# Recall stage: three waits of the ninth block row split per head and per bank, and values' products put ahead of the turns of the third group

## The diff under test

It does four things. The eight-block products of the ninth row get a semaphore of their own, `mains`. VectorE's first reduction of that row waits for `mains` of both heads, and only its reduction of the ninth block for `scored`. ScalarE's exponents of the eight blocks of head a wait for that head's maximum, and only those of the ninth block (the bank that both heads share) for the maxima of both. And in step 9 of each pair TensorE's loop calls `attend(8)` and its `count` slot before `flip(9)`.

```diff
@@ score, t == 8
-                    product(0, *parts[1])
-                    product(1, *parts[1])
+                    for a in range(2):
+                        product(a, *parts[1]).then_inc(mains, 1)
@@ TensorE's loop over the steps
                 now, ago = flip_of(step), flip_of(step - 1)
-                if now is not None:
+                values_first = step % NF == LAST_OF_TWO + 1
+                if now is not None and not values_first:
                     flip(step, *now)
                 if ago is not None:
                     attend(step - 1, *ago)
                     if (step - 1) % NF in COUNT_AT:
                         count((step - 1) // NF * len(COUNT_AT) + COUNT_AT.index((step - 1) % NF))
+                if now is not None and values_first:
+                    flip(step, *now)
@@ exps
-                act.wait_ge(maxed, 2 * e + (2 if t == 8 else a + 1))
+                act.wait_ge(maxed, 2 * e + a + 1)
...
                     if n == 9:
+                        act.wait_ge(maxed, 2 * e + 2)
                         last = part(1, P[:, a, at + 8 * TP:at + 9 * TP], psX[0:TP, a * TP:(a + 1) * TP])
@@ maxima
-                dve.wait_ge(scored, 2 * e + (2 if t == 8 else a + 1))
+                if t == 8:
+                    dve.wait_ge(mains, 2 * p + 2)
+                else:
+                    dve.wait_ge(scored, 2 * e + a + 1)
...
                     nc.vector.tensor_reduce(nm2[:, a, 0:1], psS[a][0:TP, :, 0:half * TP], op=ALU.max, axis=AX.XY).then_inc(twoed, 1)
+                    dve.wait_ge(scored, 2 * e + 2)
                     nc.vector.tensor_reduce(nm2[:, a, 1:2], psX[0:TP, a * TP:(a + 1) * TP], op=ALU.max, axis=AX.X).then_inc(twoed, 1)
```

More of the change, by code:

```diff
@@ L1405, in recall_stage @@
             s.sem(n) for n in ("pv", "out_copied", "y_mm", "added", "totalled", "inverted"))
-        ninth = s.sem("ninth_first")
+        ninth, mains = s.sem("ninth_first"), s.sem("eight_scored")
         key_in, estep = s.sem("edge_key_in"), s.sem("edge_step")
@@ L1432, in recall_stage @@
         FIRST_STEP, LAST_STEP = -9, PAIRS * NF + 4
-        LAST_OF = {2: 0, 8: 1, 17: 2}
+        LAST_OF_TWO = 8
+        LAST_OF = {2: 0, LAST_OF_TWO: 1, 17: 2}
         PROJ = 2 * TP
```

## The program it belongs to

```python
sim = jnp.einsum('bihd,bjhd->bhij', q, k)
neg = -jnp.finfo(sim.dtype).max
causal = jnp.tril(jnp.ones((n, n), dtype=bool))
sim = jnp.where(causal, sim, neg)
attn = jax.nn.softmax(sim, axis=-1)
out = jnp.einsum('bhij,bjhd->bhid', attn, v)
out = out.transpose(0, 2, 1, 3).reshape(b, n, HEADS * DIM)
return out @ Wo
```

## Baseline

| | us |
|---|---|
| median of 3 runs | 5373.61 |
| the profiled execution, its time | 5349.95 |
| its span, first to last instruction | 5348.3 |
| TensorE matmul busy | 4425.6 (83%) |
| VectorE busy | 3542.8 (66%) |
| ScalarE busy | 2162.4 (40%) |
| mean granted TensorE clock | 0.898 |

### Profiler output for the unedited kernel

How to read it: one execution, slowest core, us unless ns; L and a number is a source line. 1 busy time by engine, 2 the same in 40 slices (tenths; PEclk the granted TensorE clock), 3 DMA queues, 4 the chain that set the end, 5 groups by cost and what they waited for, 6 DMA issues and landing times. The chain is left out here.

```text
span 5348.3 us, 70724 instructions
## 1 busy us (share of the span) xinstructions
PE 4425.6 (83%) x24566; PEld 2693.8 (50%) x24566; DVE 3542.8 (66%) x8758; ACT 2162.4 (40%) x3709; POOL 968.8 (18%) x1114
## 2 busy tenths in 40 slices
PE   7676999999999999999998889999599999961004
PEld 3442444444444444444554555555389899851002
DVE  7655777777777776777554777777655556774325
ACT  1452444444444444444444454545143444320002
POOL 0232111111111111111000000000243310005771
PEclk9875999999999999999999999999599999975556
DMA  2015455666555555664643411100200010000110
GB/s 70 9 47 98 111 134 120 133 126 135 126 134 129 132 120 122 124 127 125 152 127 106 113 26 36 37 25 1 37 15 16 7 20 6 6 2 7 21 14 12
DMA packets 324608, 389.23 MB, mean 73 GB/s; under 512 B 119821, under 2 KB 274713, under 8 KB 323456
## 3 DMA queue, kind: packets, MB, share of 16 engines
q1 hardware_dynamic: 233956, 186.63, 17.5%
q0 software_dynamic: 58224, 171.28, 10.5%
q10 hardware_dynamic: 32076, 26.80, 2.8%
HBM read 313.90 MB, written 70.64 MB: 72 GB/s over the span
## 5 line engine op out<-in xcount | busy, mean ns | idle before, releaser
L1083 PE MATMUL mem_kv<-mem_weights,mem_table 128*128 128x456 f32 x4608 | 1956.2, 546 | 0.0
L1351 DVE SCALAR_TENSOR_TENSOR mem_weights<-mem_above,mem_exps 128x912 f32<-128x912 f32 x1152 | 1273.6, 1106 | 689.2 <-ACT mem_exps L1228 686.2
L1228 ACT ACTIVATE mem_exps<-mem_above 128x912 f32<-128x912 f32 x1152 | 1070.3, 930 | 934.5 <-PE mem_above L1070 934.3
L1083 PEld LDWEIGHTS mem_kv<-mem_weights,mem_table 128*128 128x128 f32 x4608 | 871.3, 189 | 567.3 <-issue 451.4
L1070 PE MATMUL mem_above<-mem_operands,mem_selector 123*128 123x456 bf16 x2304 | 636.4, 357 | 59.9 <-DMA mem_inv_z<-scratch_inv_z 34.6
L2281 DVE TENSOR_REDUCE mha_chunk_max<-mha_max_scores 114x1 f32<-114x342 f32 x864 | 440.3, 514 | 303.0 <-PE mha_max_scores L2053 286.9
L2076 PE MATMUL mha_sums<-mha_probs,mha_value_wide 114*72 114x114 f32 (+1 forms) x5184 | 607.4, 261 | 14.2 <-ACT mha_probs L2263 14.2
L2076 PEld LDWEIGHTS mha_sums<-mha_probs,mha_value_wide 114*72 114x72 f32 (+1 forms) x5184 | 559.7, 143 | 23.2 <-issue 21.0
L1070 PEld LDWEIGHTS mem_above<-mem_operands,mem_selector 123*128 123x128 bf16 x2304 | 218.1, 98 | 577.7 <-issue 465.4
L2263 ACT ACTIVATE mha_probs<-mha_scores 114x912 f32<-114x912 f32 x324 | 297.8, 930 | 378.0 <-PE mha_scores L2065 377.9
L971 POOL DMA_DIRECT2D mem_table<-in_L_ffn_tables_dram x288 | 153.3, 538 | 1366.2 <-PE mem_kv L1083 1360.5
(11 more groups left out here) (598 smaller groups left out, 5164.6 us busy)
## 6 DMA issues: line engine op xcount, KB each, us to landing
mem_table<-in_L_ffn_tables_dram POOLq DMA_DIRECT2D x288, 512.0 KB
mem_operands<-scratch_second_scores SPq DMA_DIRECT2D x216, 256.5 KB
mem_operands<-scratch_first_scores SPq DMA_DIRECT2D x288, 128.2 KB
mem_inv_z<-scratch_inv_z SPq DMA_DIRECT2D x72, 228.0 KB
scratch_second_scores<-mem_sel_parts ACTq DMA_DIRECT2D x81, 171.0 KB
scratch_first_scores<-mem_sel_parts ACTq DMA_DIRECT2D x108, 114.0 KB
scratch_mem_q<-mem_weights SPq DMA_DIRECT2D x16, 513.0 KB, 6.3
scratch_mem_keys<-mem_kvT SPq DMA_DIRECT2D x72, 114.0 KB, 8.9
```

The source lines that it names most:

```text
L1083: last = nc.tensor.matmul(acc[k][:, 0:SPAN], table[:, k, ch, :], W[:, J % 3, c, :], start=(ch == 0), stop=(ch == CHUNKS - 1))
L1228: nc.scalar.activation(E[:, J % 2, :, :], psD[J % 2][:, :, 0:SPAN], ACT.Exp).then_inc(exped, 1)
L1351: nc.vector.scalar_tensor_tensor(W[:, J % 3, :, :], psD[J % 2][:, :, 0:SPAN], 0.0, E[:, J % 2, :, :], ALU.is_ge, ALU.mult).then_inc(weight ...
```

## Forecast, written ahead of the run

TensorE was taken to bound the recall stage, busy 46.53 of 51.20 us a pair. Steady pairs gave 1.39 + 0.58 + 2.51 = 4.48 us, times 14 = 62.7; with first 3.1 and last 10.2, 76 us: 5298, range 5285 to 5345.

## On the chip

New time over old: 0.9857, so faster.

The changed kernel takes 5295.78 us (median of 4 runs, 5286.47 to 5307.96) against 5373.75: the ratio is 0.9857, with a 95% interval of 0.9837 to 0.9877. That is 78 us less, where the sum had 76. The profiled execution took 5290.05 us.

What follows compares the result with a forecast made beforehand.

Steps and rivals of the forecast that it cites:

- the sum: Over the recall stage: the gains of all pairs together, 76 us, which put the median at 5298 us.
- Maxima and exponents: On VectorE and ScalarE ahead of the turns of step 9: finer waits start the turns 1.39 us earlier.
- Values' products: On TensorE in step 9: step 8's values' products run inside the wait, taking 0.58 us off the path.
- Clock: On TensorE behind the wait in step 9: the clock stays up, saving 2.51 us a pair.
- Halving: Behind the wait: the skill's count of half a throttled stretch as lost, not followed; it would gain another 8 us.
- The last pair and the first: The recall stage's end pairs, reckoned apart: the first gains 3.1 us, the last 10.2 us.
- 14 steady pairs: The recall stage's pairs between first and last: 4.48 us gained in each, 62.7 us in all.
- The thin step: TensorE's longest pause becomes about 0.9 us; since one of 1.2 us leaves the clock at 1.00, it stays up.
- the first rival: On TensorE around the pause: the clock falls in some pairs, 24 us go back, 5322 us; chance 0.25.
- The price of a fall: In the rivals: each fall of TensorE's clock costs some 2.51 us.
- the clock falls in every pair as now: On TensorE behind the wait in step 9: only 31 us of the gain remain, 5342 us; chance 0.15.
- slower: Before the turns and at the 1.2 us pause: the clock falls twice a pair, loss 9 us, 5382 us; chance 0.04.

Runs made afterwards that it cites:

- e1: The kernel before with 28 unread products of 170 columns on TensorE ahead of the turns of step 9, waits and orders unchanged: 5317.23 us, ratio 0.9901.
- e9: The kernel before with only VectorE's finer wait for the maxima: 5419.58 us, ratio 1.0089.
- e3: The kernel before with only the new order, values' products of step 8 ahead of the turns of step 9: 5431.59 us, ratio 1.0118.
- e4: The kernel before with only ScalarE's finer wait, exponents of a head's eight blocks after that head's maximum: 5365.66 us, ratio 0.9997.
- e6: The changed kernel without its finer wait for the maxima, VectorE again waiting for both ninth blocks: 5390.51 us against 5350.23 before, ratio 1.0067.
- e2: The changed kernel with TensorE's old order, so the three finer waits alone: 10 runs from 5335.04 to 5419.89 us, ratio 0.9998 against the kernel before.
- e5: The three finer waits alone, with 12 unread products of 170 columns filling the pause: 5274.92 us against 5350.23 for the kernel before, ratio 0.9855.
- e7: The changed kernel with one edge count a pair moved from step 10 into step 9's pause, its tables made at step 6: 5263.39 us, ratio 0.9831 against before.
- e10: e6 with 8 unread products of 170 columns ahead of its turns: 5295.93 us against 5373.36 for the kernel before, ratio 0.9855.
- e11: e7 with ScalarE also copying step 8 between the two parts of the first head's exponents: 5274.35 us against 5373.36 for the kernel before, ratio 0.9820.

## Afterwards

### Why the prediction was right, and where it was thin

The parts as distances between the turns of step 9 in successive pairs, taken from pairs with the clock at 1.00 and, on the right, the usual ones of the same profile where it falls:

| kernel | clock up, us | clock falls, us | its pauses, us |
|---|---|---|---|
| before | 48.35 (e1) | 51.20 | 2.95 |
| maxima's wait alone (e9) | 48.00 | 55.6 to 57.1, twice 50.9 | 2.61 |
| order alone (e3) | 48.00 | 55.6 to 57.0 | 1.61, 0.92 |
| exponents' wait alone (e4) | 47.35 | 48.9 to 56.5 | 1.95 |
| order and exponents (e6) | 47.00 | 54.6 | 0.61, 0.92 |
| all three waits (e2) | 46.98 (e5) | 54.6 | 1.60 |
| the change | 46.64 | never | 0.26, 0.92 |

- *Maxima and exponents.* 1.39 us were computed; 48.35 - 46.98 = 1.37 measured, and alone 0.35 for the maxima (0.38 computed) and 1.00 for the exponents (1.01). Right, place by place.
- *Values' products.* 0.58 at the lower clock; at the full one 48.35 - 48.00 = 0.35, and 46.98 - 46.64 = 0.34 behind the waits. The other 0.23 belongs to the clock. Step 10's turns don't wait: the next pair's scores cover the copies, as computed.
- *Clock.* 2.51 + 0.23 = 2.74 computed, 2.85 measured by e1. Of the 78 us some 54 are the clock's (e1), and the other 24 the waits' and the order's. The runs sort by the clock: its mean over a whole run is 0.905 or more in every run of the kernels that gained (the change, e1, e5, e7, e10, e11), and 0.901 or less in every run of the others.
- *Halving.* The Trainium skill's count ("TensorE: Matmul & The Clock Gate", "HAM oscillation — how this bites in real kernels"), half of the length of the stretch, gives an estimate of 3.3 us for the 6.5 us of each pair before. This case disagrees: 2.85 were measured by e1.
- *The last pair and the first.* To the first pair's turns the stage is 1.37 us shorter (1.39 computed), from there to the second pair's 3.20 (0.37 + 1.31 + 1.39 = 3.07), and from the last pair's turns to its last product 9.3 (8.8): it took 27.9 us before and takes 18.6. The 14 steady pairs gained 4.57 us each instead of 4.48. These make the 77.9 us of the stage, where the sum had 76.
- *The thin step.* I took the clock as held because the nearest pause, 1.2 us, leaves it up. e6 has pauses of 0.61 and 0.92, each shorter than that, and it falls in 15 of 16 pairs. So the length of one pause doesn't settle it, and that row was no proof. That the clock held was luck as far as this step goes: the forecast came out on the right side by 0.35 us of pause. That the clock might follow what stands around the pause was in the first rival, with 0.25, but not how near it was.
- *The price of a fall* in the rivals, 2.51, is that of a steady pair of before. Where the clock stays down for 17 to 20 us, a fall costs 54.6 - 47.0 = 7.6 us (e6) to 57.0 - 48.0 = 9.0 (e3). The rows that I had showed such a fall: behind a pause of the same length the last pair stayed down for 20.3 us, and I priced it at 8.5 there, but not in the rivals. The rival "the clock falls in every pair as now", 5342, came true in none of the five partial versions in which it falls: e2 and e4 took as long as the kernel before, e3, e6 and e9 40 to 60 us longer. A chance of 0.04 for "slower" was too small for a case that 0.35 us of pause brings about, and its mechanism was another: not two falls a pair, but one that lasts.

What stays open: what decides whether the clock falls and when it returns. The pauses say no more than the table; in most pairs of e2 the clock fell about 1 us behind the start of the turns, in e6 at their start, in e4 anywhere from 0.2 us ahead of it to 1.6 behind or not at all. It came back in e2 and e6 mostly at or just behind the score products of 456 columns, in the kernel before already at the output products two steps ahead of those, and in its last pair with no scores at all. What TensorE's work around the pause has to do with it was not tried, and neither were unread products elsewhere in the pair: that they help by standing in the pause, and not by being more work, is likely but not shown.

### What to carry to other kernels

Read the granted clock behind a TensorE pause before the pause itself is costed: here the lower clock behind it cost 2.9 us a pair, and the wait that could be taken away 1.4. A shorter pause need not be a gain: five partial versions with shorter pauses were no faster or up to 60 us slower, until the pause was short enough or filled. Price a fall of the clock by the longest that the rows show, not by the usual one. A few unread products in a pause tell the two terms apart in one run. Real work moved there (e7) gains its own time too; whether it alone holds the clock where it would fall was not run.

### What the runs showed of the hardware that I had not expected

TensorE stood at 0.50 (1.2 GHz) for 17 us while busy all of the time (16.90 of 16.90 us in e6, 17.00 of 17.00 in e2); the last pair of the kernel before had shown 20.3 us of it, 20.19 of them busy. The length of the pause doesn't give the length of the stretch behind it: behind 2.95 us it was 6.8 us in the pairs in the middle and 20.3 in the last, behind shorter pauses (0.61 with 0.92, 1.60, 1.61 with 0.92, 2.61) mostly 17 to 20 us. And that length is steady from pair to pair in some kernels (17.0 to 17.2 us in 14 successive pairs of e2) and changes in others (0 to 20 us in e4).
